# Third layer: keys reach their row groups by selecting products on TensorE, and values are turned in four row groups at once

## The edit

Keys are no longer stored or loaded. `selector` holds, for each of the 7 heads of a chunk, a 126 x 32 matrix that picks that head's 18 rows. For each head and each quarter of the tokens, one f32 product with it puts the keys into the output rows of one group of 32 partitions; eight units of two heads go to one PSUM bank each, and VectorE adds the key mask (`k_mask`) and writes `c_k`. DRAM keeps values and queries alone, in five stores. Values are turned in four rounds that each cover all four row groups, alternating between banks 0 to 3 and 4 to 7.

```diff
+C_STORES = -(-2 * NH // C_HEADS)
+K_UNITS = NH // 2
+K_BANKS = (6, 7, 0, 1, 2, 3, 4, 5)
...
+def k_slot(head):
+
+    return divmod(2 * NH + head, C_HEADS)
...
@@ SyncE
-                    for w, tile in enumerate((c_k, c_q)):
-                        sp.dma_start(tile[rows], masks_dram[w].unsqueeze(1).broadcast_to([MASKS, NH, QUARTER])).then_inc(c_masks_loaded, 16)
-                for e in range(C_CHUNKS):
+                    sp.dma_start(c_q[rows], masks_dram[1].unsqueeze(1).broadcast_to([MASKS, NH, QUARTER])).then_inc(c_masks_loaded, 16)
+                for e in range(C_STORES):
                     sp.wait_ge(c_half0_staged, e + 1)
                     sp.wait_ge(c_half1_staged, e + 1)
                     r0 = C_HEADS * HD * e
-                    sp.dma_start(qkv_dram[r0:r0 + C_ROWS[e]], stage[e][0:C_ROWS[e]]).then_inc(c_stored[e], 16)
+                    rows = min(C_ROWS[e], 2 * NH * HD - r0)
+                    sp.dma_start(qkv_dram[r0:r0 + rows], stage[e][0:rows]).then_inc(c_stored[e], 16)
...
@@ GpSimd, cross_loads
-                for what, h0, h1 in C_LOADS:
-                    while n <= c_last(what, h1):
-                        pool.wait_ge(c_stored[n], 16)
-                        n += 1
+                for what, tile in enumerate((c_v, c_q)):
+                    for e in range(0 if what == 0 else c_last(what - 1) + 1, c_last(what) + 1):
+                        pool.wait_ge(c_stored[e], 16)
                     for g in range(GROUP):
-                        pool.dma_start(tiles_[what][TILE_HEADS * g:TILE_HEADS * g + HD, h0:h1],
-                                       source[:, what * NH + h0:what * NH + h1, g * QUARTER:(g + 1) * QUARTER]).then_inc(c_loaded[what], 16)
-
-                pool.wait_ge(c_loaded[2], 32 * GROUP)
+                        pool.dma_start(tile[TILE_HEADS * g:TILE_HEADS * g + HD],
+                                       source[:, what * NH:(what + 1) * NH, g * QUARTER:(g + 1) * QUARTER]).then_inc(c_loaded[what], 16)
+
+                pool.wait_ge(c_loaded[1], 16 * GROUP)
+                pool.wait_ge(c_keys_ready, K_UNITS)
...
@@ ScalarE, cross_attention
                 for r in range(ROUNDS):
-                    g0, b0 = 2 * (r // 2), r % 2 * GB // 2
+                    bank = 4 * (r % 2)
                     act.wait_ge(c_turned_ready, r + 1)
-                    nc.scalar.copy(dst, ps[:, 6:8, 0:GB // 2 * HD].rearrange("p g (b c) -> p g b c", c=HD)).then_inc(c_values_done, 1)
+                    nc.scalar.copy(dst, ps[:, bank:bank + GROUP, 0:GB // ROUNDS * HD].rearrange("p g (b c) -> p g b c", c=HD)).then_inc(c_values_done, 1)
...
@@ VectorE, cross_attention
+                nc.vector.memset(selector[:], 0.0).then_inc(dve_chain, 1)
+                nc.vector.reduce_max(k_mask[:], ident[:].rearrange("p (g r) -> p r g", g=GROUP)[:, HD:HD + MASKS], AX_X).then_inc(dve_chain, 1)
+                step()
+                dve.wait_ge(dve_chain, step())
+                nc.vector.tensor_copy(selector[:, :, 0:HD], ident[:, 0:C_HEADS * HD].rearrange("p (j d) -> p j d", d=HD)).then_inc(c_selector_ready, 1)
...
+                for u in range(K_UNITS):
+                    dve.wait_ge(c_keys_ready, u + 1)
+                    nc.vector.tensor_tensor(c_k[:, 2 * u:2 * u + 2].rearrange("p h (i b) -> p h i b", i=MASKS),
+                                            ps[:, K_BANKS[u]].rearrange("p (h i b) -> p h i b", h=2, i=MASKS),
+                                            k_mask[:].unsqueeze(1).unsqueeze(3).broadcast_to([P, 2, MASKS, GB]), ALU.add).then_inc(c_keys_done, 1)
...
@@ TensorE, cross_attention
                         if r == 0:
-                            pe.wait_ge(c_half0_staged, 1)
-                            pe.wait_ge(c_half1_staged, 1)
+                            pe.wait_ge(c_keys_done, 6)
                             pe.wait_ge(c_loaded[0], 16 * GROUP)
+                        elif r == 1:
+                            pe.wait_ge(c_keys_done, K_UNITS)
                         else:
-                            pe.wait_ge(c_values_done, r)
+                            pe.wait_ge(c_values_done, r - 1)
...
+                    def turn_keys(u):
+
+                        last = k_slot(2 * u + 1)[0]
+                        if u == 0:
+                            pe.wait_ge(c_selector_ready, 1)
+                        pe.wait_ge(c_half0_staged, last + 1)
+                        pe.wait_ge(c_half1_staged, last + 1)
+                        for j in range(2):
+                            e, slot = k_slot(2 * u + j)
+                            for g in range(GROUP):
+                                ins = nc.tensor.matmul(ps[TILE_HEADS * g:TILE_HEADS * (g + 1), K_BANKS[u], j * QUARTER:(j + 1) * QUARTER],
+                                                       selector[0:C_ROWS[e], slot], stage[e][0:C_ROWS[e], g * QUARTER:(g + 1) * QUARTER], start=True, stop=True)
+                        ins.then_inc(c_keys_ready, 1)
...
+                    for u in range(K_UNITS):
+                        turn_keys(u)
                     for r in range(ROUNDS):
                         turn_values(r)
-                    pe.wait_ge(c_masks_loaded, 32 * GROUP)
+                    pe.wait_ge(c_masks_loaded, 16 * GROUP)
                     pe.wait_ge(c_loaded[1], 16 * GROUP)
-                    pe.wait_ge(c_loaded[2], 32 * GROUP)
                     for r in range(TT):
 
                         if r == 0:
-                            pe.wait_ge(c_half0_staged, C_CHUNKS - 1)
-                            pe.wait_ge(c_half1_staged, C_CHUNKS - 1)
+                            pe.wait_ge(c_values_done, ROUNDS - 1)
```

More of the change, by code:

```diff
@@ L142 @@
 GB = QUARTER // TT
-C_LOADS = [(0, 0, NH), (1, 0, NH), (2, 0, 10), (2, 10, NH)]
+C_STORES = -(-2 * NH // C_HEADS)
+K_UNITS = NH // 2
+K_BANKS = (6, 7, 0, 1, 2, 3, 4, 5)
 SETS = GB // 4
@@ L146, with c_last @@
 ROUNDS = 4
-def c_last(what, h1):
-    return (what * NH + h1 - 1) // C_HEADS
+def c_last(what):
+    return ((what + 1) * NH - 1) // C_HEADS
+def k_slot(head):
+    return divmod(2 * NH + head, C_HEADS)
 def chunk_pieces(l, m):
@@ L292, in build_program @@
     parts_dram = nc.dram_tensor("parts_scratch", [4 * QK, T], BF16).ap()
-    qkv_dram = nc.dram_tensor("heads_scratch", [3 * NH * HD, T], F32).ap()
+    qkv_dram = nc.dram_tensor("heads_scratch", [2 * NH * HD, T], F32).ap()
     rows_dram = nc.dram_tensor("rows_scratch", [2, EXTRA, T], BF16).ap()
@@ L336, in build_program @@
              for i, where in enumerate([p_region + 4 * T * i for i in range(4)] + [h_region, h_region + 4 * T])]
+    selector = place("selector", [P, C_HEADS, TILE_HEADS], F32, z_region + 4 * NH * QUARTER + (4 * (BLOCKS * VW + TILE_HEADS - VW) + 31) // 32 * 32)
     heads_n = place("heads_n", [P, 2, HALF], F32, h_region)
@@ L390, in build_program @@
     mask8 = place("mask8", [P, MASKS], F32)
+    k_mask = place("k_mask", [P, MASKS], F32)
     stats = place("stats", [P, TT, 6], F32)
@@ L453, in build_program @@
         c_half1_staged = sem("c_half1_staged")
-        c_stored = [sem(f"c_stored{e}") for e in range(C_CHUNKS)]
+        c_stored = [sem(f"c_stored{e}") for e in range(C_STORES)]
+        c_selector_ready = sem("c_selector_ready")
+        c_keys_ready = sem("c_keys_ready")
+        c_keys_done = sem("c_keys_done")
         c_masks_loaded = sem("c_masks_loaded")
-        c_loaded = [sem(f"c_loaded_{x}") for x in "vqk"]
+        c_loaded = [sem(f"c_loaded_{x}") for x in "vq"]
         c_pads_ready = sem("c_pads_ready")
@@ L743, in cross_loads @@
             def cross_loads():
-                tiles_, n = (c_v, c_q, c_k), 0
                 source = qkv_dram.rearrange("(h d) n -> d h n", d=HD)
-                for what, h0, h1 in C_LOADS:
-                    while n <= c_last(what, h1):
-                        pool.wait_ge(c_stored[n], 16)
-                        n += 1
+                for what, tile in enumerate((c_v, c_q)):
+                    for e in range(0 if what == 0 else c_last(what - 1) + 1, c_last(what) + 1):
+                        pool.wait_ge(c_stored[e], 16)
                     for g in range(GROUP):
-                        pool.dma_start(tiles_[what][TILE_HEADS * g:TILE_HEADS * g + HD, h0:h1],
-                                       source[:, what * NH + h0:what * NH + h1, g * QUARTER:(g + 1) * QUARTER]).then_inc(c_loaded[what], 16)
-                pool.wait_ge(c_loaded[2], 32 * GROUP)
+                        pool.dma_start(tile[TILE_HEADS * g:TILE_HEADS * g + HD],
+                                       source[:, what * NH:(what + 1) * NH, g * QUARTER:(g + 1) * QUARTER]).then_inc(c_loaded[what], 16)
+                pool.wait_ge(c_loaded[1], 16 * GROUP)
+                pool.wait_ge(c_keys_ready, K_UNITS)
             for l in range(L):
@@ L894, in cross_attention @@
                 for r in range(ROUNDS):
-                    g0, b0 = 2 * (r // 2), r % 2 * GB // 2
+                    bank = 4 * (r % 2)
```

(45 more changed lines are left out.)

## The program it belongs to

```python
def _L2_cond_ref(x, c, qkv_w, qkv_b, ...):
    ...
    ...
    def _attention(x, qkv_w, qkv_b, proj_w, proj_b):
        n, t, d = x.shape
        scale = DH ** (-0.5)
        qkv = x @ qkv_w + qkv_b
        qkv = qkv.reshape(n, t, 3, H, DH)
        q, k, v = (qkv[:, :, 0], qkv[:, :, 1], qkv[:, :, 2])
        attn = jnp.einsum('nthd,ntkd->nthk', q * scale, k)
        attn = jax.nn.softmax(attn, axis=-1)
        out = jnp.einsum('nthk,ntkd->nthd', attn, v)
        out = out.transpose(0, 2, 1, 3).reshape(n, t, d)
        return out @ proj_w + proj_b
    ...
    x = x + gate_msa[:, None, :] * _attention(_modulate(_layernorm(x), shift_msa, scale_msa), qkv_w, qkv_b, proj_w, proj_b)
    x = x + gate_mlp[:, None, :] * _mlp(_modulate(_layernorm(x), shift_mlp, scale_mlp), fc1_w, fc1_b, fc2_w, fc2_b)
    return x
```

## The kernel as it stood

| | |
|---|---|
| time, three runs | 1067.19, 1072.8, 1131.19 us (median 1072.8) |
| profiled execution | 1068.15 us, span of its slowest core 1066.4 us |
| TensorE matmul busy | 916.7 us (86%) |
| VectorE busy | 664.6 us (62%) |
| ScalarE busy | 515.1 us (48%) |
| GpSimd busy | 208.5 us (20%) |
| DMA | 74.20 MB, mean 70 GB/s |

### Its profile

The page is one execution under the profiler, slowest core; times in us unless marked ns, Lnnn a source line. Parts: engine busy times, 40 slices in busy tenths (PEclk is TensorE's granted clock), DMA queues, the critical chain, the costliest instruction groups (busy, mean ns, idle before and its releaser), DMA issues.

```text
span 1066.4 us, 15375 instructions; the slowest of 8 cores (1050.4 to 1066.4 us)
## 1 busy us (share of the span) xinstructions
PE 916.7 (86%) x6162; PEld 516.9 (48%) x6162; DVE 664.6 (62%) x1090; ACT 515.1 (48%) x906; POOL 208.5 (20%) x211
## 2 busy tenths in 40 slices
PE   1867999999889997899999988998379889975877
PEld 1552222222368875222222247886368778862237
DVE  3555899996193666589999538373063664646733
ACT  1322477778723532357877854232105153332663
POOL 3006720000020000770000000002287000005730
PEclk9988999999998997899999999999559999986998
DMA  7375520000140036451000034105821400145400
GB/s 163 58 203 143 135 99 1 1 1 2 45 133 1 1 54 198 133 155 58 1 2 2 1 87 98 13 1 134 143 80 48 122 35 1 16 144 151 111 1 12
DMA packets 33883, 74.20 MB, mean 70 GB/s; under 512 B 5587, under 2 KB 9887, under 8 KB 33812
## 3 DMA queue, kind: packets, MB, share of 16 engines
q1 hardware_dynamic: 28020, 56.01, 19.7%
q0 software_dynamic: 5792, 17.21, 7.1%
HBM read 56.74 MB, written 16.31 MB: 68 GB/s over the span
## 4 chain that ended last, share of the span: by engine, by line
PE 60%; DVE 17%; DMA 12%; SPq 4%; ACT 4%; issue 2%; POOL 0%; DVEq 0%; ACTq 0%; POOLq 0%
PE ps L1406 14%; PE ps L1657 11%; PE ps L1643 10%; DVE maxima L1252 7%; PE ps L1614 6%; DMA k_stack<-parts_scratch 3%; PE ps L1753 3%; PE ps L1755 3%; PE ps L1754 3%; DMA parts_scratch<-parts 2%; SPq L605 2%; PE ps L1392 2%; PE ps L1529 2%; ACT prob L990 2%; DMA q_last<-parts_scratch 2%
## 5 line engine op out<-in xcount | busy, mean ns | idle before, releaser
L1252 DVE TENSOR_REDUCE maxima<-ps 128x2 f32<-128x1024 f32 x288 | 340.4, 1222 | 86.0 <-PE ps L1614 85.5
L990 ACT ACTIVATE prob<-ps 128x512 f32<-128x512 f32 x576 | 313.9, 598 | 142.1 <-PE ps L1643 140.2
L1657 PE MATMUL ps<-prob,V 128*32 128x512 f32 (+1 forms) x1280 | 176.0, 567 | 0.6 <-ACT prob L990 0.4
L1643 PE MATMUL ps<-q_stack,k_stack 118*128 118x512 bf16 x512 | 160.4, 385 | 9.7 <-ACT prob L990 6.1
L1614 PE MATMUL ps<-k_stack,q_stack 54*128 54x512 bf16 x608 | 97.8, 392 | 20.0 <-DMA k_stack<-parts_scratch 12.3
L1643 PEld LDWEIGHTS ps<-q_stack,k_stack 118*128 118x128 bf16 x512 | 36.4, 97 | 154.5 <-ACT prob L990 132.9
L1009 ACT ACTIVATE hid<-ps 128x512 f32<-128x512 f32 (+1 forms) x63 | 35.7, 567 | 89.6 <-PE ps L1406 78.0
L1753 PE MATMUL ps<-w_hi,hid_hi 128*128 128x288 f32 x234 | 71.3, 305 | 0.0
L1614 PEld LDWEIGHTS ps<-k_stack,q_stack 54*128 54x128 bf16 x608 | 24.6, 93 | 92.8 <-issue 41.2
L1754 PE MATMUL ps<-w_hi,hid_lo 128*128 128x288 f32 x234 | 69.0, 295 | 0.0
L1755 PE MATMUL ps<-w_lo,hid_hi 128*128 128x288 f32 x234 | 69.0, 295 | 0.0
(11 more groups left out here) (177 smaller groups left out, 1545.1 us busy)
## 6 DMA issues: line engine op xcount, KB each, us to landing
k_stack<-parts_scratch SPq DMA_DIRECT2D x48, 216.0 KB
q_stack<-parts_scratch SPq DMA_DIRECT2D x32, 216.0 KB
ada_tile<-ada_w SPq DMA_DIRECT2D x3, 1944.0 KB
raw<-w_fc POOLq DMA_DIRECT2D x12, 432.0 KB, 5.1
parts_scratch<-parts SPq DMA_DIRECT2D x16, 288.0 KB
raw<-w_fc POOLq DMA_DIRECT2D x12, 384.0 KB, 5.3
raw<-w_qkv SPq DMA_DIRECT2D x8, 432.0 KB, 11.9
heads_scratch<-stage SPq DMA_DIRECT2D x6, 504.0 KB
```

The lines of the kernel that those rows point to most:

```text
L990: nc.scalar.activation(prob[:, turn % 2, k], ps[:, u % 3], ACT.Exp, scale=ATTN_SCALE).then_inc(exp_done, 1)
L1252: nc.vector.reduce_max(dst, ps[:, bank:bank + 2], AX_X).then_inc(aux_free, 1)
L1643: ins = nc.tensor.matmul(ps[:, u % 3, j * width:(j + 1) * width], k_stack[0:SROWS, head, kc * P:(kc + 1) * P], q_of(l, slice(0, SROWS), he ...
L1657: ins = nc.tensor.matmul(ps[TILE_HEADS * j:TILE_HEADS * (j + 1), 7, 0:width], V[:, kc, head * VW:head * VW + TILE_HEADS], prob[:, turn % 2 ...
```

## On the chip

The kernel now needs 0.81% less time.

The kernel with the change took 1060.47 us (median of 13 runs) against 1071.23 us for the kernel before in the same rounds: a ratio of 0.9919, 95% interval 0.9895 to 0.9943. That is 8.7 us less (0.81% of 1071.23), and with the interval 6 to 11 us. The ratio, like the means over cores further on, leaves out slow executions (the longest took 1143.48 us, with a granted clock of about 0.79 on four of its cores and 0.94 on the others); without them the means are 1060.7 and 1069.4 us, while the two medians, which count them, lie 10.8 us apart. The profiled execution took 1058.8 us, its slowest core (core 4) 1057.0 us.

A forecast was written before the change was run, and what follows sets the result against it. The third layer's attention was taken to wait for transfers, not TensorE. Scores starting 13.5 us sooner and about 1 us by the clock took 1072.8 to 1058, stated as 1057 us, range 1050 to 1064.

The forecast's parts named there:

- main cause: Third layer's attention: keys' loads and the 1.15 MB of stores feeding them leave DRAM; scores begin at 757 us instead of 770.5.
- Keys ready in idle time: Before the third layer's scores: 64 selecting products, 8.8 us, start about 742 us; keys ready near 752 us while TensorE idles.
- The danger that was named: Selecting products in different column groups don't overlap: 36 us in all, kernel about 1089 us; chance of over 2% slower 0.03.
- Values and queries sooner: Third layer's remaining loads: without the keys' traffic, values land at 751 us instead of 754.7 and queries at 756 us.
- Turning in 4 to 8 us: Values turned before the first scores: alternating sets of banks hide the copies; 4 to 8 us, less if the clock stays up.
- About 1 us more by the clock: Beyond the 13.5 us from the earlier score start, about 1 us more saved by the clock.
- The sum: 13.5 us from the earlier score start plus about 1 us by the clock: 1072.8 less 14.5 is 1058, stated as 1057.

## Looking back

### Why the prediction was right, and where it was wrong

The forecast was 1057 us, a gain of 14 us or so, in a range of 1050 to 1064. The kernel took 1060.47 us against 1071.23, ratio 0.9919, a gain of 8.7 us. The direction, the range and the main cause held (keys that no longer come by DMA); the gain was sized too large, because one step missed: the loads that remain were said to land several us sooner, and did not. The time still lies in the range because the range allowed for a gain as small as 6 us (1070 - 1064), not because errors cancelled.

**The main cause.** Keys no longer go to DRAM and back, so TensorE no longer waits for their loads, and the values are turned faster in front of the first scores. From the last staging copy to the first score product it was 27.9 us and is 18.6 us (medians of eight cores), while every later stretch kept its length within 1.3 us (medians of one profiled execution each). With the keys by selecting products alone that stretch was 21.9 us; with the new turning alone 28.3 us, and the kernel took 1.0026 of the time before. The mean over the cores of the timed executions agrees: 1061.5 us before, 1054.4 with the keys alone, 1050.6 with both, 1061.4 with the turning alone. Neither part does it all: the turning is worth 3.3 us, and only once the keys are there.

**Keys ready in idle time: right.** It was said that 64 selecting products in four column groups would show as 128 records of 0.07 us, 8.8 us in all, and that VectorE's adds would keep up, with keys ready near 752 us. The 128 records took 7 us (742.0 to about 749 us), each add 0.69 us, and the last key was written at 749.9 us. TensorE then still waited 6.8 us for the values. The danger that was named, products that don't overlap and take 36 us, did not come: 55 ns from one record to the next, with records of 379 ns.

**Values and queries sooner: wrong, and this is the step that failed.** With the keys' stores and loads gone, values were put at 751 us and queries at 756, some 4 and 7 us sooner than before. They landed at 755.8 and 762.0 us, the times they had had before within about 1 us, on cores whose last staging copy began at the same 742.1 us; by the medians of eight cores the values came 1.8 us later and the queries 1.9 us sooner. The reasoning was that the loads were held by the keys' traffic, 1.15 MB of stores above all. The stores hardly held them: with the keys' stores put back beside the loads, 148 GB/s moved in the stretch instead of 104, and the queries landed only 0.8 us later, the values 1.9 us sooner. The keys' loads came too late to hold the values; in the kernel before they were issued when the values were all but in (754.7 us):

```profile
L752 POOL DMA_DIRECT2D c_k<-heads_scratch x8: 607/622/637, 753.9 to 758.2; - x8
```

That leaves them 1.1 us at the queries, which landed 20.4 us after the last staging copy with the keys stored and loaded, and 19.3 with the keys only stored. With half of the queries' heads loaded, by contrast, the queries landed 5.6 us sooner, the first score product came 4.0 us sooner, and the kernel took 0.9861 of the time before. So it is mainly their own bytes that the queries wait for; whether the number of packets, the single queue or the shape of the loads sets that time was not tried. The Trainium skill, on the page "DMA: Bandwidth & Descriptors", section "Queues, rings and completion order", says that each DMA engine takes turns between queues, a whole packet at a time. With the stores back, packets of both queues went through in the same stretch (1152 of the loads and 365 of the other queue, which had 39 without the stores), which agrees; why the loads lost so little by it no run shows.

**Turning in 4 to 8 us: right.** It took 5.0 us instead of 9.8. The clock had fallen to half in the idle stretch, as before (granted 0.50 from 755.9 us on). So the faster turning came from the four row groups and from copies that no longer stand between the rounds: 99 transposes in 3.01 us, 30 ns each (the chain names 83 of them, the window counts all), against 32 in 1.97 us, 62 ns each, at the same clock, and no gap of 0.7 us for ScalarE's copy after each round. Row groups and banks were changed together, so their shares were not measured apart. The 5.0 us include a pause of 0.9 to 2.8 us in which TensorE did nothing; where it was missing, as with the keys' stores put back, the turning took 3.5 us. The Trainium skill's page "TensorE: Matmul & The Clock Gate", section "The mechanism", says that a weight load overlaps running products only if its row group differs; the trace agrees, with weight loads of 199 ns each and a new transpose every 62 ns with two row groups and every 30 ns with four.

**About 1 us more by the clock: wrong.** The granted clock stood at 0.50 in the first score rounds too (762.1 to 782.4 us), and the stretch from the first to the second scores was 21.2 us in both kernels. VectorE's maxima, 2.30 us a round, set that stretch: VectorE was busy 17.98 of these 20.30 us, and TensorE 16.89.

**The sum.** Forecast were 13.5 us at the first score product and 1 us by the clock; measured were 9.3 us and none. The queries' landing accounts for the difference: it came at 762.0 us where 756 was forecast, and the first score product right behind it, at 762.1 us where 757 was forecast. With the landing as it was in the kernel before, the same sum would have given a start near 763 us, 7.5 us sooner than before.

### What to carry to other kernels

When a transfer is taken away, ask whether it held what is waited for next. Here some 1.2 MB of stores in another queue cost the awaited loads 0.8 us, while halving the awaited loads' own bytes brought them in 5.6 us sooner. A DMA share of 1.0 does not decide it: it read 1.05 at 184 GB/s in the kernel before and 1.03 at 100 GB/s with the change, both while TensorE waited for the values. The new start is set by the next landing in line, so read that landing from the trace before and keep it until a run shows that it moves.

A faster stage before a wait is worth nothing by itself (1.0026 with the turning alone), and worth 3.3 us as soon as the wait is gone: such changes have to be judged together.

### What the hardware showed that was not expected

TensorE can stand for microseconds in the middle of a run of like products, with no wait that the trace names. In the change this was 1.04 us inside the turning on core 4, and 0.9 to 2.8 us on the others; with the products doubled it was 4.28 us on the slowest core, and 3.8 to 5.2 us on the others. It comes at the same place on all eight cores of each kernel: after 228 of the 256 records of the doubled products, and in the change after 99 of 128 transposes. In both kernels that is after 228 weight loads, counted from the first selecting product. With the values turned as before, with the keys stored too, or with half of the queries loaded, there was no such pause (3.5 us for 128 transposes in the last two). The first packet of the instruction queue after the last staging copy came 12 to 16 us behind it in the two kernels that have the pause, and 8 to 12 us behind it in the last two, which do the same work on TensorE without one. With the values turned as before it also came 12 to 16 us behind, and the slower turning went on without such a pause. An engine that waited for its instructions is one explanation; it was not tried, and the cause stays open. In the change the pause costs little, since the queries land after the turning on every core.
